# Choice one-hots stored in two pairs, three router projections moved ahead of two down projections, and one gate half moved to banks 6 and 7

**Profile.** One profiled execution on the slowest core, in us unless ns is written; L12 is line 12 of the kernel. 1 busy time (PEld: TensorE's weight loads), 2 busy tenths in 40 slices (PEclk: granted clock), 3 DMA queues, 4 the chain that ended last, 5 costly groups with the idle time before them and its releaser, 6 DMA issues.

```text
span 849.8 us, 14600 instructions
## 1 busy us (share of the span) xinstructions
PE 827.8 (97%) x4426; PEld 699.8 (82%) x4426; DVE 550.6 (65%) x849; ACT 392.4 (46%) x626; POOL 508.9 (60%) x516
## 2 busy tenths in 40 slices
PE   8999999999999999999999999999999999999994
PEld 7878898889878888888787788888888888888884
DVE  6676877685757888998869775445555445555431
ACT  5233433343123444443752355555555555555552
POOL 2287877877148678774621525666666666666653
PEclk9999999999999999999999999999999999999998
DMA  8534343444019998850201496889998889999866
GB/s 279 184 116 165 117 144 122 137 131 151 26 37 281 285 329 264 242 175 20 105 34 37 150 336 154 210 200 195 191 218 210 206 200 194 191 208 222 205 111 85
DMA packets 70569, 145.90 MB, mean 172 GB/s; under 512 B 11776, under 2 KB 23552, under 8 KB 70528
## 3 DMA queue, kind: packets, MB, share of 16 engines
q1 hardware_dynamic: 53504, 104.90, 38.3%
q0 software_dynamic: 17024, 40.48, 25.9%
HBM read 100.37 MB, written 44.99 MB: 171 GB/s over the span
## 4 chain that ended last, share of the span: by engine, by line
PE 69%; DVE 8%; DMA 8%; issue 5%; POOL 4%; SPq 3%; ACT 1%; POOLq 0%; DVEq 0%; ACTq 0%
PE PS L226 17%; PE PS L228 17%; PE PS L227 17%; PE PS L239 9%; PE PS L1840 4%; DMA stat_d<-mean_var 3%; DVE QY L1204 2%; DMA Tz<-stat_d 2%; POOL prod L392 1%; PE PS L744 1%; DMA dsk<-in_dskip 1%; DMA prod_hl_d<-prod 1%; SPq L278 1%; POOL QY L392 1%; DVE term L1194 1%
## 5 line engine op out<-in xcount | busy, mean ns | idle before, releaser
L226 PE MATMUL PS<-QY_rounded,wh 128*128 128x512 f32 (+1 forms) x376 | 153.2, 407 | 0.0
L228 PE MATMUL PS<-QY_rounded,wl 128*128 128x512 f32 (+1 forms) x376 | 145.7, 387 | 0.0
L1530 POOL DMA_INDIRECT out_y<-QY,idy x72 | 114.5, 1590 | 44.7 <-ACT QY L1624 33.4
L227 PE MATMUL PS<-QY_rounded,wh 128*128 128x512 f32 (+1 forms) x312 | 120.0, 385 | 0.0
L2118 DVE TENSOR_TENSOR hTl<-hh,hTh 128x512 fp32r<-128x512 f32 (+1 forms) x39 | 27.5, 705 | 107.6 <-ACT hTh L1605 107.6
L1507 POOL DMA_INDIRECT xg<-xs_d,idx x64 | 77.2, 1207 | 28.8 <-POOL idx L1503 13.7
L228 PEld LDWEIGHTS PS<-QY_rounded,wl 128*128 128x128 f32 x376 | 70.6, 188 | 15.1
L226 PEld LDWEIGHTS PS<-QY_rounded,wh 128*128 128x128 f32 x376 | 71.0, 189 | 11.0
L1090 POOL TENSOR_TENSOR term<-Y,Q 128x768 f32<-128x768 f32 x32 | 59.8, 1868 | 31.1 <-PE PS L239 11.8
L1624 ACT ACTIVATE QY<-PS,WPOS 128x512 f32<-128x512 f32 x76 | 52.4, 690 | 55.0 <-PE PS L228 55.0
L2100 DVE TENSOR_TENSOR wl<-ws,wh 128x1024 fp32r<-128x1024 f32 x57 | 69.8, 1225 | 9.6 <-ACT wh L1613 9.5
(11 more groups left out here) (262 smaller groups left out, 2101.7 us busy)
## 6 DMA issues: line engine op xcount, KB each, us to landing
ws<-in_gu_w SPq DMA_DIRECT2D x38, 512.0 KB, 5.3
prod_hl_d<-QY SPq DMA_DIRECT2D x18, 576.0 KB, 3.6
ws<-in_dn_w SPq DMA_DIRECT2D x19, 512.0 KB
C<-in_ctx SPq DMA_DIRECT2D x32, 256.0 KB, 4.9
odd_high<-prod_hl_d SPq DMA_DIRECT2D x12, 576.0 KB, 6.0
odd_low<-prod_hl_d SPq DMA_DIRECT2D x12, 576.0 KB, 5.9
Tz<-kpad_d SPq DMA_DIRECT2D x20, 256.0 KB, 4.5
xs_d<-xn SPq DMA_DIRECT2D x16, 256.0 KB, 2.0
```

The lines of the kernel that those rows point to most:

```text
L226: pe.matmul(out_, lh, rh, start=first, stop=False)
L227: pe.matmul(out_, lh, rl, start=False, stop=False)
L228: return pe.matmul(out_, ll, rh, start=False, stop=last)
L1530: nc.gpsimd.indirect_dma_start(out=out, out_offset=bass.IndirectOffsetOnAxis(ap=idy[:, t:t + 1], axis=0), in_=yo[:, t], in_offset=None, co ...
```

**Old kernel.**

| | before |
|---|---|
| time, median of 3 runs (range) | 851.47 us (850.96 to 853.78) |
| the profiled execution: its own time, and its span | 851.55 us, 849.8 us |
| TensorE (PE) busy in it | 827.8 us, 97% |
| VectorE (DVE) busy | 550.6 us, 65% |
| ScalarE (ACT) busy | 392.4 us, 46% |
| GpSimd (POOL) busy | 508.9 us, 60% |
| granted TensorE clock, 380 to 500 us | 1.00 in each stretch asked for |

**Reference program.**

```python
def _route(x, gate_weight, expert_bias):          # 16 experts, groups of 4, 2 groups kept, top 4
    scores = jax.nn.sigmoid(x @ gate_weight.T)
    biased = scores + expert_bias[None, :]
    ...                                           # group scores, groups outside the best two masked
    _, sel = jax.lax.top_k(masked, TOP_K)
    w = jnp.take_along_axis(scores, sel, axis=1)
    w = w / (w.sum(-1, keepdims=True) + 1e-20)
    return (w * SCALING, sel)

def _moe(x, w, sel, gate_proj, up_proj, down_proj):
    ...
        y = jax.nn.silu(x @ g.T) * (x @ u.T) @ d.T
        return (acc + we[:, None] * y, None)
...
x = x.reshape(-1, H)
w, sel = _route(x, gate_weight, expert_bias)
out = _moe(x, w, sel, gate_proj, up_proj, down_proj)
shared = jax.nn.silu(x @ shared_gate.T) * (x @ shared_up.T) @ shared_down.T
return (out + shared).reshape(B, S, H)
```

**Modification.** The one-hots of a tile, which had the four choices innermost (`[.., n, 4]`), are laid out as two blocks of pairs (`[.., 2, n, 2]`); a table of numbers repeated twice serves for them, and a small one repeated four times for the selection mask. The routers of the last three tiles stand directly behind each other, and down projections 2 and 3 of the shared expert's group 0 stand behind them, with a step of group 1 between. The second gate half of group 1 goes to banks 6 and 7 where it went to banks 2 and 3, and the wait for the logits and for group 0's outputs moves from (1, 1) to (2, 1). ScalarE copies group 0's last two outputs after the sigmoid.

```diff
-        Tz, Tzr, Tzh = zip(*[sb_halves(f"Tz{k}", [P, D], [P, 2, P, TOPK]) for k in range(2)])
-        C2, C2r, C2h = zip(*[sb_halves(f"C2{k}", [P, DC * B, 2 * CD], [P, 2, NCOL, TOPK]) for k in range(2)])
+        Tz, Tzr, Tzh = zip(*[sb_halves(f"Tz{k}", [P, D], [P, 2, 2, P, TOPK // 2]) for k in range(2)])
+        C2, C2r, C2h = zip(*[sb_halves(f"C2{k}", [P, DC * B, 2 * CD], [P, 2, 2, NCOL, TOPK // 2]) for k in range(2)])
...
-        iota_r = sb("iota_r", [P, P, TOPK], F16)
+        iota_2 = sb("iota_2", [P, P, 2], F16)
+        iota_4 = sb("iota_4", [P, NE, TOPK], F16)
...
         def gate_bank(n, c):
-            return 2 * c if not isinstance(n, int) or n > 0 else 0
+            if isinstance(n, int) and n < 2:
+                return 6 if (n, c) == (1, 1) else 0
+            return 2 * c
...
                 x3_high(act, NT - 1)
-                y_shared_out(0, 2)
-                y_shared_out(0, 3)
                 act.wait_ge(r_in, 16 * 6)
-                act.activation(iota_r[:], free[:].unsqueeze(2).broadcast_to([P, P, TOPK]), ACT.Copy).then_inc(iota_done, 1)
+                act.activation(iota_4[:], free[:, 0:NE].unsqueeze(2).broadcast_to([P, NE, TOPK]), ACT.Copy).then_inc(iota_done, 1)
+                act.activation(iota_2[:], free[:].unsqueeze(2).broadcast_to([P, P, 2]), ACT.Copy).then_inc(iota_done, 1)
                 act.wait_ge(lg_done, 1)
                 act.activation(SC[:], LG[:], ACT.Sigmoid).then_inc(score_done, 1)
+                y_shared_out(0, 2)
                 silu(1, 0)
                 up(1, 0)
+                y_shared_out(0, 3)
                 hid_hi(1, 0)
...
-                        mm = pe.matmul(PS[:, 5, 0:NCOL], lowhot[p][:, :, r], colval[p][:, :, r],
+                        mm = pe.matmul(PS[:, 5, 0:NCOL], lowhot[p][:, r // 2, :, r % 2], colval[p][:, r // 2, :, r % 2],
...
-                    if d == 0 and (g, c) != (0, 0):
-                        if (g, c) == (1, 1):
+                    if d == 0 and (g, c) not in ((0, 0), (1, 1)):
+                        if (g, c) == (2, 1):
                             pe.wait_ge(lg_done, 1)
                             pe.wait_ge(yo_done, SLOT_T)
-                        else:
-                            pe.wait_ge(up5, {(0, 1): 1, (1, 0): 2}.get((g, c), IC * (g - 1) + c + 1))
+                        pe.wait_ge(up5, {(0, 1): 1, (1, 0): 2}.get((g, c), IC * (g - 1) + c + 1))
...
-                    if n > 12:
+                    if 12 < n < NT - 1:
                         down5(0, n - 13)
-                        router(n - 1)
-                down5(0, SLOT_T - 1)
-                router(NT - 1)
+                    if n == 13:
+                        router(12)
+                for n in range(13, NT):
+                    router(n)
+                down5(0, 2)
                 shared_step(1, 0, 3)
+                down5(0, 3)
...
-                dve.wait_ge(iota_done, 1)
-                tt(OH, EF[:].unsqueeze(2).broadcast_to([P, NT, NE, TOPK]), iota_r[:, 0:NE].unsqueeze(1).broadcast_to([P, NT, NE, TOPK]),
+                dve.wait_ge(iota_done, 2)
+                tt(OH, EF[:].unsqueeze(2).broadcast_to([P, NT, NE, TOPK]), iota_4[:].unsqueeze(1).broadcast_to([P, NT, NE, TOPK]),
...
+                def by_pair(a, t):
+                    return a[:, t].rearrange("p (a r) -> p a r", a=2).unsqueeze(2)
...
-                    dve.tensor_tensor(colhot[p][:], iota_r[:, 0:NCOL], HIF[:, t].unsqueeze(1).broadcast_to([P, NCOL, TOPK]),
+                    dve.tensor_tensor(colhot[p][:], iota_2[:, 0:NCOL].unsqueeze(1).broadcast_to([P, 2, NCOL, 2]),
+                                      by_pair(HIF, t).broadcast_to([P, 2, NCOL, 2]),
                                       ALU.is_equal).then_inc(col_hot, 1)
...
-                    dve.tensor_tensor(lowhot[p][:], iota_r[:], LOW[:, t].unsqueeze(1).broadcast_to([P, P, TOPK]),
+                    dve.tensor_tensor(lowhot[p][:], iota_2[:].unsqueeze(1).broadcast_to([P, 2, P, 2]),
+                                      by_pair(LOW, t).broadcast_to([P, 2, P, 2]),
                                       ALU.is_equal).then_inc(low_hot, 1)
```

More of the change, by code:

```diff
@@ L85, in decoder_program @@
         ident = sb("ident", [P, P])
-        Tz, Tzr, Tzh = zip(*[sb_halves(f"Tz{k}", [P, D], [P, 2, P, TOPK]) for k in range(2)])
-        C2, C2r, C2h = zip(*[sb_halves(f"C2{k}", [P, DC * B, 2 * CD], [P, 2, NCOL, TOPK]) for k in range(2)])
+        Tz, Tzr, Tzh = zip(*[sb_halves(f"Tz{k}", [P, D], [P, 2, 2, P, TOPK // 2]) for k in range(2)])
+        C2, C2r, C2h = zip(*[sb_halves(f"C2{k}", [P, DC * B, 2 * CD], [P, 2, 2, NCOL, TOPK // 2]) for k in range(2)])
         LB = DC * B
         qER, qERr = sb_twice("qER", [P, 2, DC, S])
-        with nc.sbuf_tensor("prod0_halves", [P, HOT, NCOL, TOPK], F16) as prodh:
+        with nc.sbuf_tensor("prod0_halves", [P, HOT, 2, NCOL, TOPK // 2], F16) as prodh:
             pass
@@ L1329, in decoder_program @@
         EF = sb("EF", [P, NT, TOPK], F16)
-        OH = prodh[:].rearrange("p k n r -> p (k n r)")[:, 0:NT * NE * TOPK].rearrange("p (t e r) -> p t e r", t=NT, r=TOPK)
-        OH2 = C2h[0][:].rearrange("p k n r -> p (k n r)")[:, 0:NT * NE * 2].rearrange("p (t e r) -> p t e r", t=NT, r=2)
+        OH = prodh[:].rearrange("p k a n r -> p (k a n r)")[:, 0:NT * NE * TOPK].rearrange("p (t e r) -> p t e r", t=NT, r=TOPK)
+        OH2 = C2h[0][:].rearrange("p k a n r -> p (k a n r)")[:, 0:NT * NE * 2].rearrange("p (t e r) -> p t e r", t=NT, r=2)
         OT = xn3_all[:, 0:2].rearrange("p k n -> p (k n)").rearrange("p (t r e) -> p t r e", t=NT, r=TOPK)
@@ L2071, in values @@
                     wait_apart(dve, col_hot, t + 1)
-                    dve.tensor_scalar(colval[p][:].rearrange("p n r -> p (n r)"), colhot[p][:].rearrange("p n r -> p (n r)"),
+                    dve.tensor_scalar(colval[p][:].rearrange("p a n r -> p (a n r)"), colhot[p][:].rearrange("p a n r -> p (a n r)"),
                                       tok[:, t:t + 1], None, ALU.mult).then_inc(val_hot, 1)
```

**Forecast.** TensorE, 97% busy, was taken to bound the kernel: -1.6 us for four waits, -0.3 for the layout, +0.3 for the last transposes' new wait, together -1.6 us, giving 849.8 us, range 848.0 to 852.3 us.

**After the run.** About level: a run takes 0.29% more time than it did.

| | before | after |
|---|---|---|
| time, median (range), 22 runs each | 851.47 us (849.89 to 855.11) | 854.26 us (850.78 to 857.77) |
| ratio after / before, 95% interval | | 1.0029 [1.0018, 1.0041] |
| the profiled execution: its own time, and its span | 851.55, 849.8 us | 853.48, 851.7 us |
| mean granted clock of it | 0.996 | 0.991 |

The account below looks back on a forecast made before the run.

Parts of the forecast that it names:

- the logits would come about 2.4 us earlier: Front of VectorE's serial chain: two down projections (2.7 us) leave it, about 0.3 us lost; logit sum some 2.4 us earlier.
- The new wait of the last transposes: Last tile's transposes, before the logit sum: they wait about 0.3 us more for ScalarE, counted as +0.3 us.
- the lead would carry through, as the chain has no gap of its own,: VectorE's chain from logit sum to one-hots: no gap of its own, so one-hots also start some 2.4 us earlier.
- the four waits at the placing: TensorE meets the one-hots too early at tiles 0, 1, 4 and 5; the lead covers all four, -1.6 us.
- the layout is worth 0.3 us: Placing matmuls reading every second 16-bit element, not every fourth: 0.04 us saved for eight, 0.3 us for 64.
- the 0.8 us wait hangs on the end of the placing and should stay: TensorE's wait behind the placing, for ScalarE's copy: hangs on the placing's end, so its 0.8 us should stay.
- only idle gaps and its own instructions can give or take TensorE's time: TensorE around the change: 97% busy, at full granted clock, so only idle gaps and its own instructions can give time.
- everything behind shifts rigidly: Everything behind the changed part: a full TensorE, which shifts rigidly with the -1.6 us.
- the shorter run of two could cost VectorE its double rate: VectorE's one-hots: some 0.7 us each, 9 us more for 16 tiles, about 855 us; slower by over 0.3%: chance 0.12.

**Why the prediction was wrong.**

The main cause: the change makes TensorE's clock fall to half more often, and what it saves ends in waits. In the profiled execution the granted clock was 0.50 for about 3.4 us behind 24 router matmuls of 32 columns in a row, which costs 1.7 us; behind a wait that grew from 0.8 to 2.8 us it was 0.50 again, which costs 1.5 us; and the 3.2 us that the new layout takes off TensorE shortened the path by 0.2 us only. That is 1.7 + 1.5 - 0.2 = +3.0 us from the first router to the first routed slot, beside +2.8 us in the medians and a ratio of 1.0029 [1.0018, 1.0041]. That one execution comes so near the medians is partly luck: over the 22 timed executions the mean granted clock was 0.9915, where the kernel before had 0.9945 and 0.9951 on two chips, and with 0.002 for a stretch of 3.4 us that is an estimated 1.5 to 1.8 further stretches an execution, not two. I had forecast -1.6 us.

**That the logits would come about 2.4 us earlier** was right. They came 3.4 us earlier on the time axis; counted from the first router matmul 1.3 us earlier. The profiled execution of the changed kernel had a stretch at half clock near 392 us, in code that did not change, and the one before had not; with its 1.3 us taken off the lead is 2.6 us. The new wait of the last transposes, for which I gave 0.3 us, is nearer 0.2: they start 0.40 us behind the matmul in front of them, where neighbours start 0.23 us apart.

**That the lead would carry through, as the chain has no gap of its own,** failed. The chain crosses to TensorE in its middle: 17 count matmuls, which stand in program order behind group 2's first gate half and a down projection. VectorE waited 3.66 us for them, and the one-hots started at 457.9 us where they had started at 457.0. TensorE itself was late there by the half clock behind the routers: with a down projection between routers 14 and 15, and the clock at 1.00, that wait was 1.54 us. The kernel before had its selection ready just when TensorE came to the counts (448.97 and 449.18 us), and no row of waits showed that this was a meeting point. With the counts moved forward in the changed kernel, the four waits at the placing did go, and the stretch up to the resumed down projection was 3.6 us shorter.

**That the four waits at the placing would vanish** failed with it: they grew, from 0.9 to 1.9 us on the matmuls, as TensorE now reached each tile sooner. With the new layout alone they were 1.9 us too; with the new order of routers, copies and banks alone they were 0.9 us.

**That the layout is worth 0.3 us** was the term mis-sized most. Two tiles and the gate step behind them took 2.31 us and take 1.91 us, that is 0.40 us for eight matmuls and 3.2 us for 64. That the path became 0.2 us shorter in the end, near my 0.3, is luck: the saving was ten times as large and was lost in waits. I had compared the old matmuls with 32-bit transposes and taken those for the floor. The Trainium skill, page "SBUF — State Buffer", section "Door 1: The DMA port swizzle", says that 16-bit elements can be read at steps of up to eight for free; here a step of four costs 0.05 us a matmul over a step of two, and the measurement decides. By that rule the layout would have given nothing. Whether the weight load or the moving operand pays was not tried apart.

**That the 0.8 us wait hangs on the end of the placing and should stay** failed, and it is the step that lost the layout's gain. The stretch from the counts to the resumed down projection is 36.3 to 36.5 us with the old layout and with the new. It runs through VectorE's one-hots, which did not get faster (415 and 417 ns), two GpSimd operations that wait for the last of them, ScalarE's rounding, and on VectorE four additions of 2.5 us in front of the product for which ScalarE's copies wait. So whatever TensorE saved in between made it wait longer, 2.8 us. With the new layout alone the stretch was 36.4 us, the wait 2.8 us and the time 1.0010 [0.9994, 1.0026] of the kernel before. With that product moved in front of the additions the stretch took 33.9 us and the wait was 0.4 us; with the new layout, the old order and this edit the kernel took 849.89 us, 0.9977 [0.9961, 0.9993] of the kernel before, and with this edit in the changed kernel 850.22 us, 0.9991 [0.9977, 1.0004].

**That only idle gaps and its own instructions can give or take TensorE's time** left out the clock, and the prediction has no term for it; this is the step that turned a small gain into a loss. In profiled executions, one for each of the eight kernels, the clock fell behind the last routers in all four with 24 matmuls in a row (the changed kernel, the new order alone, the counts moved forward, the product moved in the changed kernel) and in none of the four others, among them the changed kernel with a down projection between routers 14 and 15. Behind a like block of 24 near 390 us, which all eight share, it fell in five of the eight. Behind the wait for ScalarE's copy it fell in three of four with a wait of 1.8 us or more (the layout alone was spared) and in none with 0.8 us or less. The mean clocks of the timed executions say that neither fall is certain: an estimated 0.6 further stretches an execution with the new order alone, 0.3 (not apart from none) with the layout alone, and none that shows with the routers split, though both of these have the 2.8 us wait; with both the 24 matmuls and a wait of 1.8 us or more it is 1.5 to 1.9. By this estimate the fall behind the wait came oftener where the 24 matmuls stood in front of it; why is not shown. The Trainium skill, page "TensorE: Matmul & The Clock Gate", section "What's actually happening", says that the timing of the clock's monitor is free-running and does not reset when a kernel starts, so that the same kernel shows more or fewer matmuls at the low clock from run to run. That falls vary from execution to execution agrees with it.

**That everything behind shifts rigidly** was right: from the first slot's transposes to the last matmul it is 350.1 us before and 350.2 us after.

**That the shorter run of two could cost VectorE its double rate,** the way to the other side that I named, did not happen (417 ns); the loss came by another way. A slip of rounding besides: 851.47 - 1.6 is 849.9, not 849.8 us.

What stays open: with a down projection between routers 14 and 15 the stretch from the first router matmul to the first count matmul was 1.0 us shorter, not 1.7, as a new wait for a copy and the passages around it take 0.66 us; that kernel's time, 1.0015 [1.0000, 1.0030] of the kernel before, is not apart from the changed kernel's by more than the intervals. So the 1.7 us behind the routers rest on traces and mean clocks, not on times. Each half of the change alone has an interval that holds 1 (order alone 1.0014 [0.9997, 1.0031]). The moved product was not run with the old layout, so that what the layout itself gives in the fastest kernel is not known.

**What to carry to other kernels.**

Before crediting a lead on a chain, follow it through every engine that it crosses; where an in-order engine meets it in the middle, the lead ends there, and a meeting point that is just on time shows in no list of waits. Before crediting a saving on the busiest engine, look at the next place where it waits and at what that wait hangs on: if that path does not pass through the saved instructions, the saving turns into a longer wait, here 3.2 us into 0.2. Do not gather small matmuls into one block on an engine that is full otherwise: 24 in a row bought an earlier result that nothing could use and cost 1.7 us of clock in each of the four profiled executions that had them, while 8 at a time between large ones cost none in three.

**What the runs showed of the hardware.**

- The placing matmuls (128x128 weights, 124 columns, 16-bit) cost 0.40 us less for eight when both operands are read at every second element, not at every fourth: 291 to 218 ns for one, its weight load 118 to 97 ns.
- 24 matmuls of 32 columns, back to back and with PE shown busy at 2.00 of 2.00 us, were followed by a granted clock of 0.50 in nine of twelve cases (four of four late in the kernel, five of eight early). Busy time alone does not show that the clock will hold. Each such stretch lasted about 3.4 us and cost 1.3 to 1.7 us.
- VectorE writes the 16-bit one-hot at the same speed with an innermost run of two as of four elements (417 and 415 ns for 512).
